# Graph convolution with layer norm: shift step taken out, TensorE reordered, new prologue and tail

**Trace summary.** How to read it: one execution, slowest core, us unless ns; L and a number is a source line. 1 busy time by engine, 2 the same in 40 slices (tenths; PEclk the granted TensorE clock), 3 DMA queues, 4 the chain that set the end, 5 groups by cost and what they waited for, 6 DMA issues and landing times.

```text
span 68.6 us, 1324 instructions
## 1 busy us (share of the span) xinstructions
PE 55.7 (81%) x409; PEld 50.7 (74%) x409; DVE 50.4 (74%) x124; ACT 44.7 (65%) x87; POOL 43.0 (63%) x83
## 2 busy tenths in 40 slices
PE   1998598999999999999999999999999959532100
PEld 1995495989899999898989889898989849320000
DVE  0003503389999999899998999998999985799520
ACT  0712437698988898979797797979796880206200
POOL 5000600000898989879798989898797989895300
PEclk9999999999999999999999999999999999995555
DMA  0659999999306997989877999989324150505190
GB/s 0 182 143 276 307 290 291 284 296 276 102 0 179 272 245 231 281 234 271 251 192 223 260 299 275 264 245 275 103 64 137 25 153 0 153 2 151 53 253 0
DMA packets 25942, 12.92 MB, mean 189 GB/s; under 512 B 848, under 2 KB 25936, under 8 KB 25936
## 3 DMA queue, kind: packets, MB, share of 16 engines
q1 hardware_dynamic: 25232, 12.52, 67.0%
q10 hardware_dynamic: 704, 0.33, 1.7%
HBM read 8.65 MB, written 4.19 MB: 187 GB/s over the span
## 4 chain that ended last, share of the span: by engine, by line
PE 72%; DVE 12%; issue 4%; ACT 4%; POOL 4%; DVEq 0%; ACTq 0%; POOLq 0%
PE hg_ps L345 22%; PE sum_ps L365 22%; PE hg_ps L350 10%; PE xT_ps L332 10%; PE hg_ps L324 5%; DVE stats L570 3%; DVE vals L557 3%; POOL rstd L289 3%; DVE rows L563 2%; ACT gate L480 2%; ACT xT_hi L473 2%; PE hg_ps L376 1%; DVE var_eps L577 1%; DVE rows L592 1%; PE hg_ps L337 1%
## 5 line engine op out<-in xcount | busy, mean ns | idle before, releaser
L296 POOL TENSOR_SCALAR rows<-rows,rstd,shift 128x128 f32<-128x128 f32 x56 | 24.5, 453 | 4.2 <-DVE shift L583 4.2
L289 POOL TENSOR_TENSOR rstd<-var_eps,minus_half 128x4 f32<-128x4 f32 (+1 forms) x17 | 16.6, 974 | 10.3 <-DVE var_eps L577 9.4
L345 PE MATMUL hg_ps<-wcat_hi,xT_hi 128*128 128x256 f32 x64 | 20.2, 328 | 1.1 <-ACT xT_hi L473 1.0
L365 PE MATMUL sum_ps<-vals,mask 128*128 128x128 f32 x124 | 17.4, 282 | 2.8 <-DVE vals L557 1.8
L365 PEld LDWEIGHTS sum_ps<-vals,mask 128*128 128x128 f32 x124 | 15.1, 191 | 4.8 <-ACT mask L488 3.5
L345 PE MATMUL hg_ps<-wcat_lo,xT_hi 128*128 128x256 f32 x64 | 17.2, 281 | 0.0
L350 PE MATMUL hg_ps<-wcat_hi,xT_lo 128*128 128x256 f32 x64 | 15.0, 282 | 0.0
L480 ACT ACTIVATE gate<-hg_ps 128x512 f32<-128x512 f32 (+1 forms) x17 | 9.7, 573 | 7.3 <-PE hg_ps L350 7.1
L504 ACT ACTIVATE hg_ps<-bias_f 128x1024 f32<-128x1024 f32 x14 | 14.4, 1026 | 0.0
L549 DVE TENSOR_TENSOR xT_lo<-xT_ps,xT_hi 128x512 fp32r<-128x512 f32 x16 | 11.0, 685 | 4.5 <-ACT xT_hi L473 4.5
L345 PEld LDWEIGHTS hg_ps<-wcat_hi,xT_hi 128*128 128x128 f32 x64 | 12.1, 190 | 2.5 <-DVE wcat_lo L542 1.0
(11 more groups left out here) (38 smaller groups left out, 24.4 us busy)
## 6 DMA issues: line engine op xcount, KB each, us to landing
rows<-in_x SPq DMA_DIRECT2D x16, 256.0 KB, 5.1
adj_sb<-in_adj SPq DMA_DIRECT2D x16, 256.0 KB, 4.7
out<-rows SPq DMA_DIRECT2D x15, 256.0 KB, 2.8
out<-rows ACTq DMA_DIRECT2D x1, 128.0 KB, 2.1
out<-rows SPq DMA_DIRECT2D x1, 128.0 KB, 2.4
w_nat<-in_L_gnn_W_loop SPq DMA_DIRECT2D x1, 64.0 KB, 2.0
wg_nat<-in_L_gnn_Wg_loop ACTq DMA_DIRECT2D x1, 64.0 KB, 2.1
bias_f<-in_L_gnn_b_loop ACTq DMA_DIRECT2D x1, 64.0 KB, 4.5
```

The costliest lines, as they stand in the source:

```text
L289: pool.tensor_tensor(rstd[:, g, span(graphs)], var_eps[:, g, span(graphs)], minus_half[:, span(graphs)], ALU.pow).then_inc(rstd_ready, 1)
L296: ts = pool.tensor_scalar(rows[:, g, b, :], rows[:, g, b, :], rstd[:, g, b:b + 1], shift[:, g, b:b + 1], ALU.mult, ALU.add)
L345: pe.matmul(hg_ps[g % 2][:, b, :, :], xT_hi[:, g % 2, b * N:(b + 1) * N], w[:, :, :], start=clear and b % 2 == 0 and i == 0, stop=True, sk ...
L365: mm = pe.matmul(sums_of(g, graphs)[:, b - graphs[0], :], mask[:, g % MASKS, b, :], vals[:, g % VALS, b, :], start=True, stop=True)
```

**Timings so far.**

| what | value |
|---|---|
| median time (3 runs) | 69.8 us (69.78 to 70.54) |
| profiled execution, its own time | 70.34 us |
| span of the profile | 68.6 us |
| TensorE matmul busy | 55.7 us (81%) |
| TensorE weight load busy | 50.7 us (74%) |
| VectorE busy | 50.4 us (74%) |
| ScalarE busy | 44.7 us (65%) |
| GpSimd busy | 43.0 us (63%) |

**Reference program.**

```python
def direction(x, W, Wg, b, bg, adj_t):          # relation 1 only
    h = x @ W.T
    g = h @ Wg.T
    vals = (h + b) * sigmoid(g + bg)
    return (adj_t == 1).float() @ vals
y = x + relu(direction(x, W_loop, Wg_loop, b_loop, bg_loop, adj.T))
out = (y - mean(y)) / sqrt(var(y) + 1e-5)       # over the 128 features of a node
```

**Change tried.**

`shift` is no longer made for groups that GpSimd normalises: it uses mean (`stats[..., 1]`) and `rstd` directly, (y - mean) * rstd, right after it has made `rstd` of the same group. TensorE projects a group in one piece, then transposes the group two ahead, then makes the sums of the group before. The orders of ScalarE and VectorE follow. The biases of the first two groups are no longer added by matmuls from a split copy: VectorE copies them into the first bank, ScalarE into the second. The warm-up is 6 matmuls of 512 columns instead of 16 transposes. The bias loads move from ScalarE's queue to SyncE's, the load of the first x from SyncE's to ScalarE's. Of the third group from the end ScalarE normalises two graphs and GpSimd two.

```diff
-NORM_POOL = {LAST - 1: (), LAST: ()}
-NORM_ACT = {LAST - 1: (0, 1, 2, 3), LAST: ()}
+NORM_POOL = {LAST - 2: (0, 1), LAST - 1: (), LAST: ()}
+NORM_ACT = {LAST - 2: (2, 3), LAST - 1: (0, 1, 2, 3)}
...
 # SyncE
             sp.dma_start(w_nat[:, 0, :], w_loop).then_inc(w_in, 16)
+            sp.dma_start(bias_f[:, 0, :], b_loop.partition_broadcast(128)).then_inc(bias_in, 16)
+            sp.dma_start(bias_f[:, 1, :], bg_loop.partition_broadcast(128)).then_inc(bias_in, 16)
-            load_x(0)
...
 # GpSimd
-                    pool.wait_ge(shift_ready, g + 1)
+                    pool.wait_ge(rstd_ready, upto(g))
                     for b in norm_pool(g):
-                        ts = pool.tensor_scalar(rows[:, g, b, :], rows[:, g, b, :], rstd[:, g, b:b + 1],
-                                                shift[:, g, b:b + 1], ALU.mult, ALU.add)
+                        ts = pool.tensor_scalar(rows[:, g, b, :], rows[:, g, b, :], stats[:, g, b, 1:2],
+                                                rstd[:, g, b:b + 1], ALU.subtract, ALU.mult)
             for g in range(GROUPS):
-                if g >= 1:
-                    normalise(g - 1)
                 make_rstd(g)
+                normalise(g)
...
 # TensorE
+            touch_banks(WARM_UP)          # 6 matmuls of 512 columns
...
             pe.wait_ge(wlo_ready, 2)
-            pe.wait_ge(hi_ready, 1)
-            project_hi(0, range(GB), clear=True)
-            pe.wait_ge(lo_ready, 1)
-            project_lo(0, range(GB))
-            pe.wait_ge(bias_step, 2)
-            add_bias(0, start=False).then_inc(hg_done, 1)
             transpose_x(1)
-            for s in range(2, GROUPS + 2):
...
+            for g in range(GROUPS):
+                pe.wait_ge(hi_ready, g + 1)
+                if g == 0:
+                    pe.wait_ge(first_filled, 2)
+                else:
+                    pe.wait_ge(bias_filled, g)
+                project_hi(g, 0)
+                pe.wait_ge(lo_ready, g + 1)
+                project_lo(g, 0)
+                if g + 2 < GROUPS:
+                    transpose_x(g + 2)
+                if g >= 1:
+                    aggregate(g - 1)
+            project_hi(LAST, 1)
+            project_lo(LAST, 1)
+            aggregate(LAST)
...
 # ScalarE
+            act.dma_start(rows[:, 0, :, :], x_g[0]).then_inc(x_in[0], 16)
...
+            copy_hi(0)
+            fill_bias(1)
+            copy_hi(1)
+            for g in range(GROUPS):
+                make_gate(g)
+                if g + 2 < GROUPS:
+                    copy_hi(g + 2)
+                make_mask(g)
+                if g + 2 < GROUPS:
+                    fill_bias(g + 2)
+            normalise(LAST - 2)
+            normalise(LAST - 1)
...
 # VectorE
+            dve.wait_ge(banks_touched, 1)
+            dve.wait_ge(bias_in, 32)
+            for b in range(0, GB, 2):
+                dve.tensor_copy(hg_ps[0][:, b:b + 2, :, :].rearrange("p b a d -> p b (a d)"),
+                                bias_f[:, :, :].rearrange("p a d -> p (a d)").unsqueeze(1)
+                                .broadcast_to([128, 2, 2 * D])).then_inc(first_filled, 1)
             dve.wait_ge(whi_ready, 2)
...
-            for s in range(GROUPS):
-                copy_lo(s)
-                if s >= 2:
-                    make_y(s - 2, 0)
-                if s >= 3:
-                    make_shift(s - 3)
-                if s >= 1:
-                    make_vals(s - 1, 0)
-                if s >= 2:
-                    measure(s - 2, 0)
-                    scale_var(s - 2, 0)
-            make_shift(LAST - 2)
+            copy_lo(0)
+            copy_lo(1)
+            for g in range(LAST):
+                make_vals(g, 0)
+                if g + 2 < GROUPS:
+                    copy_lo(g + 2)
+                if g >= 1:
+                    make_y(g - 1, 0)
+                    measure(g - 1, 0)
+                    scale_var(g - 1, 0)
             make_vals(LAST, 0)
             make_y(LAST - 1, 0)
             measure(LAST - 1, 0)
             scale_var(LAST - 1, 0)
+            make_shift(LAST - 2)
             make_vals(LAST, 1)
```

More of the change, by code:

```diff
@@ L21 @@
 EPS = 1e-5
-HALF = 64
 GB = 4
@@ L29 @@
 VALS = 3
-WARM_UP = 16
-FILLED = 2
+WARM_UP = 6
 STEEP = 1024.0
-NORM_POOL = {LAST - 1: (), LAST: ()}
-NORM_ACT = {LAST - 1: (0, 1, 2, 3), LAST: ()}
+NORM_POOL = {LAST - 2: (0, 1), LAST - 1: (), LAST: ()}
+NORM_ACT = {LAST - 2: (2, 3), LAST - 1: (0, 1, 2, 3)}
 NORM_DVE = {LAST: (0, 1, 2, 3)}
@@ L53, in gnn_resnorm_kernel @@
         ident = sb("ident", [128, 128], F32)
-        shares = sb("shares", [128, 128], F32R)
+        ones = sb("ones", [128, 128], F32R)
         minus_half = sb("minus_half", [128, GB], F32)
@@ L61, in gnn_resnorm_kernel @@
         bias_f = sb("bias_f", [128, 2, D], F32)
-        bias_rows = sb("bias_rows", [128, 1, 2 * D], F32R)
         warm = sb("warm", [128, 1], F32)
@@ L112, in gnn_resnorm_kernel @@
         ident_ready = sem("ident_ready")
-        const_ready = sem("const_ready")
+        ones_ready = sem("ones_ready")
+        half_ready = sem("half_ready")
         wgT_done = sem("wgT_done")
@@ L119, in gnn_resnorm_kernel @@
         wlo_ready = sem("wlo_ready")
-        bias_step = sem("bias_step")
+        banks_touched = sem("banks_touched")
+        first_filled = sem("first_filled")
         bias_filled = sem("bias_filled")
@@ L269, in _ @@
         def _(pool):
+            pool.memset(ones[:, :].bitcast(F32), 1.0).then_inc(ones_ready, 1)
             pool.memset(ident[:, :], 0.0).then_inc(ident_cleared, 1)
-            pool.memset(shares[:, :].bitcast(F32), 1.0 / HALF).then_inc(const_ready, 1)
-            pool.memset(minus_half[:, :], -0.5).then_inc(const_ready, 1)
+            pool.memset(minus_half[:, :], -0.5).then_inc(half_ready, 1)
             pool.wait_ge(ident_cleared, 1)
@@ L275, in _ @@
                                base=0, pattern=[[-1, 128]], channel_multiplier=1).then_inc(ident_ready, 1)
[L278 to L284, removed]
+            pool.wait_ge(half_ready, 1)
             def make_rstd(g):
@@ L321, in _, with touch_banks @@
         def _(pe):
-            def keep_busy(n):
-                for _ in range(n):
-                    pe.transpose(hg_ps[0][:, 0, 0, :], ident[:, :], ident[:, :])
+            def touch_banks(n):
+                for i in range(n):
+                    mm = pe.matmul(hg_ps[i // 2 % 2][:, i % 2 * 2:i % 2 * 2 + 2, :, :].rearrange("p b a d -> p (b a) d"),
+                                   ones[:, :], ones[:, :].unsqueeze(1).broadcast_to([128, 4, 128]),
+                                   start=True, stop=True)
+                mm.then_inc(banks_touched, 1)
             def transpose_x(g):
@@ L333, in transpose_x, with project_hi, project_lo @@
                 t.then_inc(xT_done, 1)
[L335 to L344, removed]
+            def project_hi(g, i):
+                for b in parts(g)[i]:
+                    for w in (wcat_hi, wcat_lo):
                         pe.matmul(hg_ps[g % 2][:, b, :, :], xT_hi[:, g % 2, b * N:(b + 1) * N], w[:, :, :],
-                                  start=clear and b % 2 == 0 and i == 0, stop=True, skip_group_check=True)
-            def project_lo(g, graphs):
-                for b in graphs:
+                                  start=False, stop=True, skip_group_check=True)
+            def project_lo(g, i):
+                for b in parts(g)[i]:
                     mm = pe.matmul(hg_ps[g % 2][:, b, :, :], xT_lo[:, g % 2, b * N:(b + 1) * N], wcat_hi[:, :, :],
                                    start=False, stop=True, skip_group_check=True)
[L352 to L356, removed]
+                mm.then_inc(hg_done, 1)
             def aggregate(g):
@@ L367, in aggregate @@
                     mm.then_inc(sums_done, 1)
+            pe.wait_ge(ones_ready, 1)
+            touch_banks(WARM_UP)
             pe.wait_ge(ident_ready, 1)
-            keep_busy(WARM_UP)
             pe.wait_ge(wg_in, 16)
@@ L375, in _ @@
             pe.wait_ge(wgT_copied, 1)
-            pe.matmul(hg_ps[1][:, 0, 0, :], w_nat[:, 0, :], wgT[:, 0, :], start=True, stop=True)\
+            pe.matmul(xT_ps[1][:, 0:128], w_nat[:, 0, :], wgT[:, 0, :], start=True, stop=True)\
                 .then_inc(wprod_done, 1)
@@ L381, in _ @@
             pe.wait_ge(wlo_ready, 2)
-            pe.wait_ge(hi_ready, 1)
-            project_hi(0, range(GB), clear=True)
-            pe.wait_ge(lo_ready, 1)
-            project_lo(0, range(GB))
-            pe.wait_ge(bias_step, 2)
-            add_bias(0, start=False).then_inc(hg_done, 1)
-            transpose_x(1)
-            for s in range(2, GROUPS + 2):
[L391 to L415, removed]
+            transpose_x(1)
+            for g in range(GROUPS):
[14 more added lines that the diff above has]
+            aggregate(LAST)
             pe.wait_ge(row_max_ready, 1)
@@ L457, in _ @@
             act.dma_start(wg_nat[:, 0, :], wg_loop).then_inc(wg_in, 16)
```

(26 more changed lines are left out.)

**Estimate beforehand.** The prediction took VectorE, busy 9.46 of 10 us, as the bound in the middle. From 69.8 us it took 2.3 for the middle groups, 0.9 for the tail and zero for the prologue: 66.6 us, range 65.2 to 68.6.

**Effect.** Run time went up by 20.9%.

The changed kernel takes 84.75 us (median of 4 runs, 84.67 to 85.34) against 70.07 us for the kernel before (69.78 to 70.54): 1.209 times as long, 95% interval 1.200 to 1.218. Its profiled execution has a span of 83.2 us, against 68.6 us.

What follows compares the result with a forecast made beforehand.

Steps and rivals of the forecast that it cites:

- also loses its wait on shift: GpSimd in the middle groups: no longer waits for shift once that step is gone; no size given.
- The way to a slower time: Bias copy delays first projection 1.5 us, TensorE waits 0.1 us a group for filled banks: 72.7 us; slower had chance 0.09.
- GpSimd's room: Middle of the run: GpSimd has over 1.3 us left of 10 us, while VectorE is busy 9.46.
- The shift step: VectorE, middle groups: removal frees 0.20 us, 0.03 to 0.06 returns; net 0.16 us a group, 2.3 us over 14 groups.
- TensorE's order: Middle groups: projection, transposes and sums follow each other with inputs made a group earlier, so TensorE should not become the bound.
- The prologue: Start of kernel: bias copies move first projection from 8.11 to near 9.3 us, removed bias matmuls give that back; zero.
- The tail: End of kernel: last group's product goes ahead of VectorE's 1.12 us stand before a shift, worth about 0.9 us.
- The sum: Whole kernel: 69.8 - 2.3 - 0.9 = 66.6 us; faster by over 2% had chance 0.77.

**Why the prediction was wrong.**

**The main cause.** The kernel got slower because GpSimd's 128x128 tensor-scalar takes 795 ns when one of its two operations is a subtract, where multiply-then-add took 453 ns in the kernel before, and because GpSimd sets the pace of the changed kernel: 70% of the chain that ended last lies on it, 4% before. With the subtract alone replaced by an add, everything else of the change left as it is, the instruction took 453 ns and the kernel 65.82 us (one run) in place of 84.75; with multiply-then-add on the same operands 449 ns and 66.09 us (both compute other values from the same inputs). The 54 instructions account for it: 54 x (0.795 - 0.449) = 18.7 us, and 84.75 - 66.09 = 18.7 us. In the kernel before, with only this instruction changed, the time was 88.17 us (one run).

**The step that failed.** The prediction priced what left VectorE and said of GpSimd only that it "also loses its wait on shift". It gave GpSimd's new instruction no price of its own, which comes to taking it at the old one's 453 ns, and it named no slower way that went through it. Four instructions of 453 ns and a power of about 1.0 us are 2.8 us of a 3.12 us group, so GpSimd could lose about 0.08 us an instruction before a group took longer than before. It lost 0.34. The way to a slower time that the prediction named, a late bias copy and a TensorE that waits for filled banks, was not what happened: it came to 72.7 us, and with the old instruction and the shift put back on GpSimd and the rest of the change kept the kernel took 69.66 us.

**GpSimd's room was also misread.** The prediction took GpSimd's idle time, 1.37 us in the 10 us from 40 to 50 us, for room, and VectorE for the engine without slack. But 1.15 us of it was GpSimd's wait for `shift`, which VectorE could make only after GpSimd's own power. From the timeline of the kernel before:

```profile
46.45 1.75 POOL L296 TENSOR_SCALAR rows<-rows,rstd,shift 128x128 f32<-128x128 f32 x4 [0.30 <-DVE shift L583]
48.31 1.01 POOL L289 TENSOR_TENSOR rstd<-var_eps,minus_half 128x4 f32<-128x4 f32 x1
49.62 1.75 POOL L296 TENSOR_SCALAR rows<-rows,rstd,shift 128x128 f32<-128x128 f32 x4 [0.30 <-DVE shift L583]
```
In this group of 3.17 us GpSimd worked, waited 0.30 us for `shift` and stood still 0.11 us more. With 0.11 us a group to spare it was nearly the bound already.

**The Trainium skill on this.** The page "GPSIMD Engine Reference", section "4.1 Engine selection", has a row on elementwise add, multiply and max, where it calls one-input work on GpSimd "roughly line-rate"; subtract is not in the row, and no operation has a price of its own there. Two instructions here with the same one input tile and the same shape differ by a factor of 1.77, 795 to 449 ns; for this instruction the measurement decides.

**The same pair on VectorE** is no trap: there (y - mean) * rstd, from the same statistics, ran two 128x128 instructions in 0.60 us in the last group of the changed kernel, as in the kernel before.

```profile
78.96 0.60 DVE L572 TENSOR_SCALAR rows<-rows,stats,rstd 128x128 f32<-128x128 f32 x2 [0.33 <-POOL rstd L281]
```

**The shift step, forecast at 0.16 us a group net on VectorE.** The direction was right, the size too small and the engine another one. (14 groups of 0.16 us are 2.2 us, where the prediction wrote 2.3.) With multiply-then-add in place of the subtract a group took 2.81 us against 3.12 us before, 0.31 us less. GpSimd works in it without a wait, and its share of the chain that ended last is 61%, so that the 2.81 us are GpSimd's: a power of 1.01 us, four instructions in 1.74 us and a handover of 0.10 us from the one to the others. With the shift put back in the new order a group took 3.02 us, and there too GpSimd did nothing but work and wait for `shift`. The 0.21 us between the two are the wait of 0.30 us against the handover of 0.10 us; the other 0.10 us to the 3.12 came with the new order, as far as GpSimd let it show.

**TensorE's order should not become the bound: right.** With the shift put back and the rest of the change kept, the kernel took 69.66 us, ratio 0.990 (0.982 to 0.998) to the kernel before.

**The prologue, put at zero: too favourable.** The forecast had the bias copies delay the first projection from 8.11 to 9.3 us and the removed bias matmuls give that back. The projection began at 8.73 us, but its twelve matmuls then took 2.70 us, to 11.43, where they took 1.49 us before (the last section shows how far apart they began). The first power of GpSimd came at 18.24 us where it was at 17.00 us: a loss of 1.2 us, and 0.9 to 1.8 us over the six traces with the new prologue (17.93 to 18.77 us).

**The tail, put at 0.9 us: too large.** The forecast was that the last group's product, set ahead of VectorE's 1.12 us wait for `rstd`, would win most of that wait. With multiply-then-add, from the start of the power of the last group but one to the end of the span was 64.2 - 56.94 = 7.3 us, before 68.6 - 60.91 = 7.7 us: 0.4 us. The 1.12 us wait of VectorE there was gone, but another one for `rstd`, of 0.45 us, stood before the last shift.

**The sum.** The forecast of 66.6 us is near the 66.09 us that the change takes with a cheap pair on GpSimd, but by luck: about 2 us more was gained in the middle (14 x 0.31 = 4.3 us) than forecast, and 1.7 us less at the two ends.

**What to carry to other kernels.**

When an algebraic rewrite saves a step, price the new form of each instruction on the engine that runs it, from a row of the same form and the same operation; a count of operations and inputs is not a price, and for this instruction on GpSimd an add and a subtract had different ones. Look at how much room an engine next to the bound has per instruction before loading it, and do not count as room a wait for another engine that itself waits for this one. When a kernel has become slower after a change of many parts, compare the mean ns of each group before and after; here that pointed to the part, and runs with that instruction alone changed confirmed it. That an add costs no more than before suggests keeping the negated mean and computing (y + (-mean)) * rstd; no run here made that, so what the negation would cost is open.

**What the runs showed that was not expected.**

GpSimd's tensor-scalar on 128x128 float32 with two scalars took 449 to 453 ns with (multiply, add) and (add, multiply), and 794 to 799 ns with (subtract, multiply) and (multiply, subtract), in both kernels and for scalars from two tiles. These are means of a run's 54 or 56 instructions. Why subtract costs more inside GpSimd is not shown, nor whether the extra grows with the size; only this size was run.

In the prologue of the changed kernel TensorE's matmuls began 0.21 us apart, and from about 12.9 us on 0.12 us apart, with no change in their form. From the timeline of the kernel after:

```profile
9.30 0.41 PE L333 MATMUL hg_ps<-wcat_hi,xT_hi 128*128 128x256 f32 x1
9.51 0.41 PE L333 MATMUL hg_ps<-wcat_lo,xT_hi 128*128 128x256 f32 x1
...
13.06 0.28 PE L333 MATMUL hg_ps<-wcat_hi,xT_hi 128*128 128x256 f32 x1
13.18 0.28 PE L333 MATMUL hg_ps<-wcat_lo,xT_hi 128*128 128x256 f32 x1
```
In the kernel before the same matmuls came 0.12 us apart from 8.42 us on. The granted clock reads 1.00 in both stretches, so the rows do not say what slowed them; before the slow stretch TensorE had waited 1.11 us for x and 0.42 us for the weights. The cause stays open.
